# Host layout of weights and tokens: one gap-free block for each transfer

**Profiler page.** The page is one execution under the profiler, slowest core; times in us unless marked ns, Lnnn a source line. Parts: engine busy times, 40 slices in busy tenths (PEclk is TensorE's granted clock), DMA queues, the critical chain, the costliest instruction groups (busy, mean ns, idle before and its releaser), DMA issues.

```text
span 84.1 us, 1592 instructions; the slowest of 8 cores (83.1 to 84.1 us)
## 1 busy us (share of the span) xinstructions
PE 78.2 (93%) x504; PEld 64.3 (76%) x504; DVE 57.5 (68%) x134; ACT 54.2 (64%) x125; POOL 43.6 (52%) x41
## 2 busy tenths in 40 slices
PE   5999997998599999999999999999999999999960
PEld 2326885997499957896889986589888988888950
DVE  0255735999599599979998999483346359952140
ACT  2436339849999859993989305999996057715300
POOL 1050509945934606591499798997980200970000
PEclk9999999999999999999999999999999999999999
DMA  0989999999985999999999999999999600000002
GB/s 8 245 135 229 262 302 337 339 305 238 266 327 132 347 190 276 236 226 234 404 356 328 326 323 326 328 366 324 347 327 331 261 8 0 4 0 0 0 0 62
DMA packets 4551, 19.04 MB, mean 226 GB/s; under 512 B 512, under 2 KB 1472, under 8 KB 3520
## 3 DMA queue, kind: packets, MB, share of 16 engines
q1 hardware_dynamic: 4160, 18.64, 73.3%
q10 hardware_dynamic: 384, 0.31, 1.2%
HBM read 18.79 MB, written 0.16 MB: 225 GB/s over the span
## 4 chain that ended last, share of the span: by engine, by line
PE 71%; DMA 10%; ACT 5%; issue 4%; SPq 2%; ACTq 2%; POOL 2%; DVE 1%; DVEq 0%
PE bank L1078 14%; DMA wx_sb<-in_wx 10%; PE bank L1067 9%; PE bank L1135 8%; PE bank L1154 7%; PE bank L1106 5%; PE bank L1116 5%; PE bank L1171 4%; PE bank L1090 4%; PE bank L1190 4%; ACT wx_hi L774 3%; PE bank L1174 2%; PE bank L1126 2%; POOL wx_lo L929 2%; PE bank L1038 1%
## 5 line engine op out<-in xcount | busy, mean ns | idle before, releaser
L365 DVE SCALAR_TENSOR_TENSOR acc<-bank,pack_b,acc 128x255 f32<-128x255 f32 (+2 forms) x36 | 15.0, 471 | 3.0 <-ACT acc L694 2.1
L920 POOL TENSOR_TENSOR acc<-acc,last_tap 128x506 f32<-128x506 f32 x6 | 7.6, 1266 | 10.1 <-DVE acc L365 10.1
L1078 PE MATMUL bank<-wgu_sb,xr 128*128 128x352 f32 x40 | 12.6, 462 | 0.0
L929 POOL TENSOR_TENSOR wx_lo<-wx_sb,wx_hi 128x512 fp32r<-128x512 f32 x6 | 7.6, 1287 | 5.1 <-ACT wx_hi L774 5.1
L935 POOL TENSOR_TENSOR m<-m,s_own 128x512 f32<-128x512 f32 x8 | 10.0, 1272 | 0.3 <-DVE m L381 0.3
L1078 PEld LDWEIGHTS bank<-wgu_sb,xr 128*128 128x128 f32 x40 | 7.3, 190 | 3.5
L381 DVE TENSOR_TENSOR_SCAN m<-m,bank 128x512 f32<-128x512 f32 x8 | 9.4, 1202 | 0.0
L694 ACT ACTIVATE acc<-bank,pack_b 128x256 f32<-128x256 f32 x16 | 9.0, 573 | 0.0
L1067 PEld LDWEIGHTS bank<-xrT,wz_sb 128*128 128x128 f32 x64 | 7.6, 192 | 1.6 <-issue 1.2
L1067 PE MATMUL bank<-xrT,wz_sb 128*128 128x128 f32 x64 | 7.9, 276 | 1.0 <-issue 1.0
L1038 PE MATMUL bank<-xrT_hi,wx_hi 128*128 128x256 f32 x24 | 7.0, 293 | 0.8 <-POOL wx_lo L929 0.8
(11 more groups left out here) (140 smaller groups left out, 172.6 us busy)
## 6 DMA issues: line engine op xcount, KB each, us to landing
wgu_sb<-in_wgu SPq DMA_DIRECT2D x5, 704.0 KB, 16.6
wz_sb<-in_wz SPq DMA_DIRECT2D x2, 1024.0 KB, 18.3
m<-decay_rows SPq DMA_DIRECT2D x2, 1024.0 KB, 10.9
wo_sb<-in_wo SPq DMA_DIRECT2D x2, 1024.0 KB, 21.3
mi_sb<-in_mi SPq DMA_DIRECT2D x2, 1024.0 KB, 30.1
wd_sb<-in_wd SPq DMA_DIRECT2D x2, 896.0 KB, 25.2
wx_sb<-in_wx SPq DMA_DIRECT2D x3, 512.0 KB, 9.6
cp<-decay_rows SPq DMA_DIRECT2D x2, 512.0 KB, 12.6
```

Source lines behind the costliest of these rows:

```text
L365: ins = dve.scalar_tensor_tensor(a, pb[:, jj * SEQ:jj * SEQ + SEQ - s], conv_w[:, tile, TAPS - 1 - s:TAPS - s], a, ALU.mult, ALU.add)
L920: made(pool.tensor_tensor(place, place, last_tap_place(unit)[:, :, TAPS - 1:SEQ], ALU.add), "last_tap_ready")
L929: pool.tensor_tensor(wx_lo[:, n, :], wx_sb[:, WX_AT[unit]:WX_AT[unit] + WX_SIZE[unit]], wx_hi[:, n, :].bitcast(F32), ALU.subtract).then_in ...
L1078: ins = pe.matmul(pb[:, 0:BLK], xrawT[:, k, :], w[:, gu, k, :], start=(k == 0), stop=(k == KH - 1))
```

**Timings so far.**

| | before |
|---|---|
| time, median of 3 runs | 85.88 us (85.44 to 85.93) |
| the profiled execution's own time | 86.02 us |
| its span on the slowest core (core 0) | 84.1 us |
| spans of all cores | 83.1 to 84.1 us |
| TensorE busy | 78.2 us (93%) |
| VectorE, ScalarE, GpSimd busy | 57.5, 54.2, 43.6 us |
| read from memory | 18.79 MB, 225 GB/s over the span |
| granted TensorE clock | 0.998 on core 0, 1.000 on the others |

**Computes.**

```python
xn = layernorm(x)                                   # x: 4 x 256 x 256
# branch 1
z, xBC, dt = split(rmsnorm(xn, ln1) @ in_proj.T)    # 2048, 2048 + 2 * 64, 32 heads
xBC = silu(causal_conv4(xBC) + conv_b)
h_t = exp(A * dt) * h_(t-1) + dt * x_t * B_t;  y_t = h_t . C_t + D * x_t
x1 = xn + rmsnorm(y * silu(z), mnorm) @ out_proj.T
s = x1 + (silu(gate) * up) @ mlp_out.T              # gate, up = rmsnorm(x1, ln2) @ mlp_in.T
# branch 2
e = shared_expert(xn) + 2.5 * sum over the top 2 of 8 experts, by weight
out = x + s * silu(e)
```

**Change tried.** The host now stores each array so that a part that one transfer takes lies in memory as one block: the part's number becomes the outermost axis, and partitions come behind it. `x`, `wx`, `wgu`, `wz`, `wd`, `wo` and `mi` change; `mo` and the packs were already read whole. The transfers keep their order, their number, their bytes and their destinations; only the addresses that they read differ. The numbers of banks 3 and 6 are also exchanged in `FILL_ORDER` from the fill of `("x", 5)` on.

```diff
@@ -62,15 +62,15 @@
 
 FILL_ORDER = (
     [(("xr", 0), 0), (("xr", 1), 1), ("dt", 2), (("x", 0), 3), (("x", "bc"), 4), (("x", 1), 5), ("cum", 6), (("x", 2), 7),
-     (("x", 7), 0), (("x", 3), 1), (("x", 4), 2), (("x", 5), 3), (("z", 1), 6), (("x", 6), 5), (("z", 0), 7), (("xt",
-     0, PRE), 1), (("xt", 0, OWN), 4), (("g", 0), 2), (("up", 0), 1), ("sb", 4), (("g", 2), 2), (("up", 2), 3),
-     ("eye", 1), (("z", 3), 7), (("xt", 1, PRE), 5), (("xt", 1, OWN), 4), (("cy", 0), 6), (("g", 1), 5), (("up", 1),
-     4), (("z", 2), 5), (("xt", 2, PRE), 0), (("xt", 2, OWN), 2), (("y", 0), 4), (("cy", 1), 6), (("xt", 3, PRE), 7),
-     (("xt", 3, OWN), 3), (("ht", 0), 5), (("cy", 2), 0), (("y", 1), 2), (("cy", 3), 6), (("ht", 1), 7), (("g", 4),
-     3), (("up", 4), 5), (("g", 3), 4), (("up", 3), 2), (("y", 2), 3), (("y", 3), 0), (("ht", 2), 4), ("op", 7),
-     (("ht", 3), 2), ("down", 5), ("ssq", 6), (("x1t", 0), 3), (("x1t", 1), 0), (("mg", 0), 2), (("mu", 0), 4),
-     (("mg", 1), 6), (("mht", 0), 7), (("mu", 1), 3), (("mht", 1), 0), (("mdown", 0), 5), (("mdown", 1), 2), (("mht",
-     2), 6), (("mht", 3), 7)])
+     (("x", 7), 0), (("x", 3), 1), (("x", 4), 2), (("x", 5), 6), (("z", 1), 3), (("x", 6), 5), (("z", 0), 7), (("xt",
+     0, PRE), 1), (("xt", 0, OWN), 4), (("g", 0), 2), (("up", 0), 1), ("sb", 4), (("g", 2), 2), (("up", 2), 6),
+     ("eye", 1), (("z", 3), 7), (("xt", 1, PRE), 5), (("xt", 1, OWN), 4), (("cy", 0), 3), (("g", 1), 5), (("up", 1),
+     4), (("z", 2), 5), (("xt", 2, PRE), 0), (("xt", 2, OWN), 2), (("y", 0), 4), (("cy", 1), 3), (("xt", 3, PRE), 7),
+     (("xt", 3, OWN), 6), (("ht", 0), 5), (("cy", 2), 0), (("y", 1), 2), (("cy", 3), 3), (("ht", 1), 7), (("g", 4),
+     6), (("up", 4), 5), (("g", 3), 4), (("up", 3), 2), (("y", 2), 6), (("y", 3), 0), (("ht", 2), 4), ("op", 7),
+     (("ht", 3), 2), ("down", 5), ("ssq", 3), (("x1t", 0), 6), (("x1t", 1), 0), (("mg", 0), 2), (("mu", 0), 4),
+     (("mg", 1), 3), (("mht", 0), 7), (("mu", 1), 6), (("mht", 1), 0), (("mdown", 0), 5), (("mdown", 1), 2), (("mht",
+     2), 3), (("mht", 3), 7)])
 FILLS = {key: (bank, sum(b == bank for _, b in FILL_ORDER[:n])) for n, (key, bank) in enumerate(FILL_ORDER)}
 assert len(FILLS) == len(FILL_ORDER)
 
@@ -270,17 +270,17 @@
             def load_wx(n):
                 first, last = WX_CHUNKS[n][0], WX_CHUNKS[n][-1]
                 cols = slice(WX_AT[first], WX_AT[last] + WX_SIZE[last])
-                sp.dma_start(wx_sb[:, cols], wx[:, cols]).then_inc(loaded_wx[n], 16)
+                sp.dma_start(wx_sb[:, cols], wx[P * cols.start:P * cols.stop].rearrange("(p n) -> p n", p=P)).then_inc(loaded_wx[n], 16)
 
             def load_c():
                 sp.dma_start(pack_c[:], pack_c_in).then_inc(loaded_c, 16)
 
             def load_wz(half):
                 cols = slice(half * DIN // 2, (half + 1) * DIN // 2)
-                sp.dma_start(wz_sb[:, :, cols], wz[:, :, cols]).then_inc(loaded_wz[half], 16)
+                sp.dma_start(wz_sb[:, :, cols], wz[half]).then_inc(loaded_wz[half], 16)
 
             def load_gu(n):
-                sp.dma_start(wgu_sb[:, n, :], wgu[:, n]).then_inc(loaded_gu[n], 16)
+                sp.dma_start(wgu_sb[:, n, :], wgu[n]).then_inc(loaded_gu[n], 16)
 
             def load_decays(n):
 
@@ -298,26 +298,26 @@
 
             def load_wo(half):
                 tiles = slice(half * CT // 2, (half + 1) * CT // 2)
-                sp.dma_start(wo_sb[:, tiles, :], wo[:, tiles]).then_inc(loaded_wo[half], 16)
+                sp.dma_start(wo_sb[:, tiles, :], wo[half]).then_inc(loaded_wo[half], 16)
 
             def load_wd(half):
 
                 for u in X_SPLIT:
                     await_full(sp, ("x", u))
                 tiles = slice(half * FT // 2, (half + 1) * FT // 2)
-                sp.dma_start(wd_sb[:, tiles, :], wd[:, tiles]).then_inc(loaded_wd[half], 16)
+                sp.dma_start(wd_sb[:, tiles, :], wd[half]).then_inc(loaded_wd[half], 16)
 
             def load_mi(n):
                 for u in X_SPLIT:
                     await_full(sp, ("x", u))
-                sp.dma_start(mi_sb[:, n, :], mi[:, n]).then_inc(loaded_mi[n], 16)
+                sp.dma_start(mi_sb[:, n, :], mi[n]).then_inc(loaded_mi[n], 16)
 
             def load_mo():
                 for q in range(QUADS):
                     await_full(sp, ("z", q))
                 sp.dma_start(mo_sb, mo).then_inc(loaded_mo, 16)
 
-            sp.dma_start(x_sb[:, PRE, :], x[:, PRE, :]).then_inc(loaded_x[PRE], 16)
+            sp.dma_start(x_sb[:, PRE, :], x[PRE]).then_inc(loaded_x[PRE], 16)
             sp.dma_start(pack_a[:], pack_a_in).then_inc(loaded_a, 16)
             load_wx(0)
             load_wx(1)
@@ -748,7 +748,7 @@
                 is_free(ins, ("ht", n))
 
             def begin():
-                act.dma_start(x_sb[:, OWN, :], x[:, OWN, :]).then_inc(loaded_x[OWN], 16)
+                act.dma_start(x_sb[:, OWN, :], x[OWN]).then_inc(loaded_x[OWN], 16)
                 act.dma_start(pack_b[:], pack_b_in).then_inc(loaded_b, 16)
                 act.preload_act_table_set("natural_log_exp_and_others")
                 act.wait_ge(loaded_b, 16)
@@ -1280,6 +1280,10 @@
 
         return w.reshape(k, P, -1).transpose(1, 0, 2)
 
+    def halves(w, axis):
+
+        return np.stack(np.split(w, 2, axis))
+
     proj = a["L0_attn_in_proj_w"]
     wxT = rows(proj[DIN:DIN + XCH].T, KH)
     units = {u: wxT[:, :, DIN:] if u == "bc" else wxT[:, :, 2 * P * u:2 * P * u + 2 * P] for u in X_ORDER}
@@ -1311,12 +1315,12 @@
         return np.concatenate([cols[n].reshape(P, c) for n, c in parts], 1)
 
     shared = {
-        "wx": np.concatenate([units[u].reshape(P, -1) for u in X_ORDER], 1),
-        "wgu": gu,
-        "wz": rows(proj[:DIN].T, KH),
-        "wd": rows(np.pad(down_rows, ((0, FT * P - FFALL), (0, 0))), FT),
-        "wo": rows(a["L0_attn_out_proj_w"].T, CT),
-        "mi": mlp,
+        "wx": np.concatenate([np.concatenate([units[u].reshape(P, -1) for u in c], 1).ravel() for c in WX_CHUNKS]),
+        "wgu": gu.transpose(1, 0, 2),
+        "wz": halves(rows(proj[:DIN].T, KH), 2),
+        "wd": halves(rows(np.pad(down_rows, ((0, FT * P - FFALL), (0, 0))), FT), 1),
+        "wo": halves(rows(a["L0_attn_out_proj_w"].T, CT), 1),
+        "mi": mlp.transpose(1, 0, 2),
         "mo": rows(a["L0_attn_mlp_out_w"].T, MT),
         "pack_a": pack(PACK_A, 0),
         "pack_b": pack(PACK_B, 0),
@@ -1328,7 +1332,7 @@
     for core in range(CORES):
         b, half = divmod(core, HALVES)
         before = x[b, half - 1] if half else np.zeros((P, HID), f32)
-        own = {"x": np.ascontiguousarray(np.stack([before, x[b, half]], 1))}
+        own = {"x": np.ascontiguousarray(np.stack([before, x[b, half]]))}
         feeds.append({f"in_{n}": w for n, w in (own | shared | {"pack_c": packs_c[half]}).items()})
 
     nc = bacc.Bacc("TRN2", target_bir_lowering=False, num_devices=1)
```

**After the run.** Run time went down by 1.0%.

| | before | after |
|---|---|---|
| time, median of 4 runs | 85.66 us (85.26 to 85.93) | 84.75 us (84.48 to 84.89) |
| ratio, with its 95% interval | | 0.9898 (0.9857 to 0.9938) |
| the profiled execution's own time | 86.02 us | 84.66 us |
| its span, slowest core | 84.1 us (core 0) | 82.8 us (core 6) |
| its spans, all cores | 83.1 to 84.1 us, mean 83.5 | 82.0 to 82.8 us, mean 82.4 |

The kernel is 1.0% faster. The spans of all eight cores became shorter, by 1.1 us in the mean, and TensorE works as long as before: time went out of waits.

A forecast was written before the change was run, and what follows sets the result against it. TensorE, busy 78.2 us, was taken to set the time. Removing 1.01 us and about half of 0.8 us gave 1.4 us on core 0; bounded by the next core, 0.9 us was taken; forecast 85.0 us, range 84.1 to 86.1.

The forecast's parts named there:

- Where the change acts: Only ahead of TensorE's matmul after matmul from 23.06 to 80.88 us; nothing at the end, where late weights arrive in time.
- Reads gain 10%: Early DMA reads: wz lands 1.65 us sooner, removing TensorE's 1.01 us wait; third in_wx part comes 0.9 us sooner.
- The third part of wx: ScalarE idles 1.43 us for it; landing 0.9 us sooner, it takes about half of TensorE's 0.8 us split waits.
- The wait called "issue" is wz's transfer: TensorE's 1.01 us ahead of the first gate projection is the wz transfer, issued at 6.42 us, landed at 22.9 us.
- The next core bounds the gain: Core 0 gains 1.4 us, but the next core, at 83.8 us, bounds that unless it gains too; 0.9 us taken.
- Banks 3 and 6: Their exchange costs nothing: TensorE refills bank 3 at 20.37 us without a wait; ScalarE has read bank 6 by 18.2 us.
- The strongest way to be slower: 16 DMA engines crowd one memory part; reads 10% slower, wz at 24.6 us, 87.5 us; chance 0.10 slower by over 1%.

**Why the prediction was right in its time, and where its steps missed.**

wx comes in five transfers; ScalarE and GpSimd split its later units (2, 7, 3, 4, 5, 6 in this order) for TensorE, which after unit 5 makes the first gate projection, with wz. The main cause of the gain: rows that lie near each other are read faster (from 20 to 23 us 342 GB/s per core for 275, means of the eight), and that made both things sooner for which TensorE's first gate projection waits. One is unit 5, which was held up by ScalarE's wait for an earlier part of wx and by its long issue of a store; the other is wz. The projection's start moved from 22.16 to 21.01 us (mean of the cores), the spans by 1.12 us. With x, wx, wz and wgu in blocks and all else as before, the kernel took 84.80 us, ratio 0.987; the whole change took 84.75 us for 85.66, ratio 0.9898. With x and wx alone it was 0.9992, with wz and wgu alone 0.9966. With wz and wgu in blocks (four kernels) each of 32 cores began the projection 1.42 to 1.52 us after unit 5; with x and wx alone in blocks, six of eight cores began it 0.09 us after wz had landed.

- *Where the change acts.* The prediction said: only ahead of the long run of matmuls. That held. Span less start of the projection is 61.3 us before and after, and leaving the late weights strided cost nothing (84.80 us).
- *Reads gain 10%.* It assumed this for wz and for the first parts of wx. wz on core 0 went from 16.5 to 14.5 us from issue to landing, 12%, but in the mean of the cores from 15.4 to 14.3 us, 7%; it landed 1.9 us sooner there because SyncE also issued it 0.85 us sooner. The third part of wx (units 2 and 3), which was to come 0.9 us sooner and to take 0.4 us out of TensorE's waits for the split, came 0.25 us sooner on core 0 and 0.07 us in the mean (11.31 to 11.24 us). This term was mis-sized: core 0's wait ahead of unit 2 stayed (0.55 and 0.60 us). Its wait ahead of unit 5, 0.27 us, did go, but behind a store whose issue took 0.60 us for 1.03.
- *What it missed.* For ScalarE it read core 0 alone, the one core of eight where ScalarE had no second wait. On the seven others ScalarE waited 0.3 to 1.2 us for units 6 and 7, which now land at 12.7 for 13.4 us, and that wait is gone. And ScalarE stood 0.60 to 1.41 us at the issue of a 16 KB store, now 0.60 us on every core. Neither was in the sum.
- *The wait called "issue" is wz's transfer.* Right. Where unit 5 was brought forward and wz left strided, TensorE waited up to 1.3 us for it, until 0.1 us after it landed. Of the other cores it said that this wait was 0.2 us or nothing. That holds, but wz was a limit there all the same: it hardly made them wait, yet wz landed at 21.9 us and the projection began at 22.16 us. So this limit lay right behind the first one: x and wx alone in blocks gave 0.9992.
- *The next core bounds the gain.* It took 1.4 us on core 0 and let the next core, with 83.8 us, bound the gain, "unless it gains too". With that bound the gain is 0.3 us, without it 1.4 us, and the 0.9 us is a choice between the two that no row gives. The other cores gained too: all are at 82.0 to 82.8 us now, core 0 by 1.55 us and the others by 1.1 us in the mean, through waits that weren't in the sum. So it is in good part luck that 0.9 us agrees with the 0.91 us measured.
- *Banks 3 and 6.* Right: the exchange alone gave 0.9997.
- *The strongest way to be slower.* Reads of one block crowding one part of the memory, 87.5 us: no sign of it. The rates rose in the same stretches, in the mean of the cores 304 to 325 GB/s (10 to 12 us) and 275 to 342 GB/s (20 to 23 us).

What stays open is why nearness helps. The pieces are the same in number and size: 4551 packets and 19.04 MB in both profiles. With 512 unused bytes behind each row wz still landed at 20.1 us (19.9 without them, 21.9 before), so it isn't a merging of rows into longer reads there. The Trainium skill, "DMA: Bandwidth & Descriptors", section "Latency and other measured facts", reports lower rates where the distance from one partition's row to the next is a large power of two (207 GB/s at 512 KiB, 103 at 4 MiB, and 214, the full rate, with 4 KiB added to the latter), infers that the partitions' streams then hit the same memory channels, and advises to pad that distance or to lay tiles out contiguously. The advice agrees with the measured 1.0%. The cause it infers was not tested here: the distances are 17 KB for wx and 27.5 KB for wgu, no powers of two, and 16 KB for wz, and the part of wx with units 6 and 7 landed 0.8 us sooner in blocks all the same.

Open too is what ScalarE's store waits for when its issue is long. It was long only in kernels with strided wz and wgu. The same page, section "Issuing engines are not separate DMA queues", says that transfers started by different engines run on the same 16 DMA engines and interleave. That the layout of SyncE's reads changes the cost of ScalarE's store fits that sharing; which transfer holds the issue was not tried.

**What to carry to other kernels.**

Look at all cores before a wait is given a price: the slowest core's waits need not be those of the seven others. Where several transfers feed one engine in turn, note for each when it lands and when it is needed: one that lands 0.3 us ahead of its use is the next limit, and a repair of one alone shows little (nothing measurable and 0.3% alone, 1.3% together). A large weight that is read in parts is worth storing part by part, since it costs nothing on the chip; it pays where something waits for the transfer, and for the late weights it gave nothing that can be measured. Gaps of 512 bytes did no harm to wz and wgu, with pieces of 4 and 5.5 KB, and in the one execution profiled they took about half of what wx had gained. The length of its rows (2 to 4 KB) need not be the reason, since those of the part that landed later, with units 6 and 7, are 4 KB too.

**What was not expected of the hardware.**

The issue of a 16 KB store on ScalarE's queue took 0.60 us on all 32 cores of the four kernels with wz and wgu in blocks, and 0.60 to 1.64 us on the 32 cores of the four with them strided, with the same instruction in both. The store just ahead of it, 16 KB too, took 0.35 us in all. The long issue counts as no busy time: it shows only as a long duration in the queue's row and as "issue" ahead of the next instruction. With x and wx alone in blocks ScalarE came to the store 0.7 us sooner (16.4 for 17.1 us, means), and the issue ended only 0.4 us sooner.
